# Second layer of a two-layer graph network: three whole one-hot buffers in turn for two half buffers, and a 2-column opening matmul

## Chip, core and metric

The kernel runs on one core of one Trainium2 chip. The metric is the device time of one execution in microseconds (us), as the median of several runs. In the code `pe` is TensorE, `dve` VectorE, `act` ScalarE, `pool` GpSimd and `sp` SyncE; PEld is TensorE's weight load. A trailing q (DVEq, PEldq) is an engine's instruction queue, which also carries out register work.

## What is computed

Two message-passing layers over 6250 nodes of 128 channels and 200,000 edges that are sorted by `dst`:

```python
h = relu(layernorm(x))
x = x + gnn0(h, edges, edge_attr, edge_weight)   # first layer: an MLP for each edge, summed by dst
h = relu(layernorm(x))
agg = segment_sum(h[src], dst)                   # second layer: a plain sum over edges
x = x + relu(relu((h + agg) @ W1 + b1) @ W2 + b2)
```

The targets follow dst = 6250 * u^2 with u uniform, so the lowest nodes have by far the most edges. An edge tile is 128 edges in a row of the sorted list; there are 1568 tiles. In the second layer `h` is split into three bf16 parts where rows are gathered, and is used as f32 where they are counted.

## The kernel before

The first layer (up to about 2100 us) isn't touched by the change. The sum of the second layer is made in two ways. The 2280 lowest nodes are cut into 228 windows of ten nodes (`NWIN`, `CW`), and for each window the kernel counts how many edges come from each source node: for a tile of 128 edges VectorE builds a one-hot of the source's row (`hot_src`, 128 x 128, compare with `iota_b`, line 1139) and a one-hot of the pair of target and source column (`hot_key`, 128 x 500, line 1142), and TensorE multiplies them into a 128 x 500 table of counts in PSUM (`p_c`, line 745). ScalarE moves the finished table out (line 587) and TensorE multiplies it with the nodes' features (`row_sums`, line 760). The edges of all other nodes are gathered row by row by GpSimd (line 470) and summed by TensorE (`sum_rows`, line 726); their 80 edge pairs run beside the counting.

The order is written out by hand. There are 19 batches (k = 0 to 18) of 12 windows (i = 0 to 11; window number k + 19 i, so i = 0 holds the nodes with most edges). In a batch, TensorE does for each i: `sum_rows` if i is 0, 3, 6 or 9; `count_window`, which opens the table with a matmul of zeros (line 739), runs the visits, and closes it with a 2-column matmul (line 749); then a slice of `row_sums` for the batch before (not for i = 11). VectorE does for each i: `pair_hots` if i is 0, 3, 6 or 9 (line 934); `window_hots` (lines 1139 and 1142); then, for i = 0, 3, 6, 9, `pair_sums` (line 1084), which waits until TensorE has done `sum_rows` of the same i. At the end of a batch VectorE does `add_rows` (line 1158), which waits for the last slice of `row_sums`.

The tiles of a window are worked off in visits of `VTS[i]` tiles: 8, 8, 6, 6, 6, 4, 4, 4, 4, 4, 4, 4 for i = 0 to 11. The number of visits is read from a table at run time; a window's last visit may cover tiles that hold none of its edges. A visit is two halves. Each half has a buffer of its own (tiles 0 to 3 and 4 to 7 of `hot_src` and `hot_key`), shared by all windows: VectorE waits on `c_hot_free`, fills a half and signals `c_hot`; TensorE waits on `c_hot`, multiplies the half and signals `c_hot_free`. Thus while TensorE reads one half, VectorE can fill the other.

Of the kernel before, what the change touches and what calls it, by code (L numbers as in the profile page):

```python
# [7 lines left out]
BF16 = mybir.dt.bfloat16  # L8
# [6 lines left out]
P = 128  # L15
# [41 lines left out]
CK = CW * TP  # L57
VTS = (8, 8, 6, 6, 6, 4, 4, 4, 4, 4, 4, 4)
VT = max(VTS)
VH = VT // 2  # L60
CB = 12
NCB = 19
SLOT = CB // RING
# [6 lines left out]
MAX_VISITS = -(-NTILE // min(VTS))  # L70
assert len(VTS) == CB and all(v % 2 == 0 for v in VTS) and NTILE < VISIT and VISIT * (NTILE + 1) < 2 ** 24

# [3 lines left out]
def gnn_program(nc, x, ea, ew, src, src_tiles, dst_tiles, dst_blocks, We1, be1, We2, be2, Wt, bt, Wn1, bn1, Wn2, bn2,  # L76
                W1, b1, W2, b2, out):
    ctx = ExitStack()
    with ctx:
        def sb(name, shape, dt=F32):  # L80
            return ctx.enter_context(nc.sbuf_tensor(name, shape, dt))

        def sem(name):
            return ctx.enter_context(nc.semaphore(name))
# [43 lines left out]
        CROW = CB * CW  # L128
        HOT = VT * (P + CK) // 2
        sizes = [EC, RING * BLK, RING * 2 * BLK, 2 * BLK]  # L130
# [16 lines left out]
        at += NT * CROW  # L147
        hot_src = arena[:, at:at + VT * P // 2].bitcast(BF16).rearrange("p (t c) -> p t c", t=VT)
        at += VT * P // 2
        hot_key = arena[:, at:at + VT * CK // 2].bitcast(BF16).rearrange("p (t c) -> p t c", t=VT)  # L150
        dst_t = sb("dst_t", [P, NTILE], I32)
# [27 lines left out]
        left = big[:, GT * D * NP3:GT * D * NP3 + GT * D].rearrange("p (t d) -> p t d", t=GT)  # L179
        ef = sb("ef", [P, 2, BLK])  # L180

        efs = [ef, arena[:, sum(sizes):sum(sizes) + 2 * BLK].rearrange("p (q c) -> p q c", q=2)]
# [104 lines left out]
        src_loaded = sem("src_loaded")  # L287
        c_hot = sem("c_hot")
        c_hot_free = sem("c_hot_free")
        c_built = sem("c_built")  # L290
# [316 lines left out]
        def _(pe):  # L607
# [121 lines left out]

            seen = pe.alloc_register("seen")  # L730
            pe.reg_mov(seen, 0)

            def count_window(k, i):

                entry = pe.value_load(win_row[0:1, bass.ds(k + i * NCB, 1)], min_val=0, max_val=VISIT * (NTILE + 1) - 1)
                visits = nc.s_assert_within((entry // VISIT + (VTS[i] - 1)) // VTS[i], 1, MAX_VISITS,
                                            skip_runtime_bounds_check_because="the entry's form")
                pe.wait_ge(c_moved, k * CB + i + 1)
                pe.matmul(p_c[i % 2], zeros[:, 0:P], zeros[:, :], start=True, stop=False, skip_group_check=True)
                with pe.Fori(0, visits):  # L740
                    used = pe.snap(seen, min_val=0, max_val=NWIN * MAX_VISITS * 2)
                    for h in (0, 1):
                        pe.wait_ge(c_hot, used + (h + 1))
                        for t in range(h * VH, h * VH + VTS[i] // 2):
                            m = pe.matmul(p_c[i % 2], hot_src[:, t, :], hot_key[:, t, :], start=False, stop=True,  # L745
                                          skip_group_check=True)
                        m.then_inc(c_hot_free, 1)
                    pe.reg_add(seen, seen, 2)
                pe.matmul(p_c[i % 2][:, 0:2], zeros[:, 0:P], zeros[:, 0:2], start=False, stop=True, skip_group_check=True)\  # L749
                  .then_inc(c_built, 1)  # L750
# [56 lines left out]
        def _(dve):  # L807
# [310 lines left out]

            seen = dve.alloc_register("seen")
            dve.reg_mov(seen, 0)  # L1120

            iota_v = iota_b[:, :].rearrange("p (a c) -> p a c", a=1)

            def window_hots(k, i):
# [6 lines left out]
                with dve.Fori(0, visits) as v:  # L1131
                    at = nc.s_assert_within(first + v * VTS[i], 0, NTILE - 1,
                                            skip_runtime_bounds_check_because="the last visit begins at a tile")
                    made = dve.snap(seen, min_val=0, max_val=NWIN * MAX_VISITS * 2)
                    n = VTS[i] // 2
                    for h in (0, 1):
                        dve.wait_ge(c_hot_free, made + (h + 1))
                        half_src = src_b_all[:, h * n:NTILE + VT][:, bass.ds(at, n)].rearrange("p (t a) -> p t a", a=1)
                        dve.tensor_tensor(hot_src[:, h * VH:h * VH + n, :], iota_v.to_broadcast([P, n, P]),  # L1139
                                          half_src.to_broadcast([P, n, P]), ALU.is_equal)  # L1140
                        for t in range(n):
                            m = dve.tensor_scalar(hot_key[:, h * VH + t, :], iota_k[:, :], win_off[:, bass.ds(win, 1)],  # L1142
                                                  key_all[:, h * n + t:NTILE + VT][:, bass.ds(at, 1)],
                                                  ALU.add, ALU.is_equal)
                        m.then_inc(c_hot, 1)
                    dve.reg_add(seen, seen, 2)

            dve.wait_ge(win_loaded, 16)
            dve.sem_inc(c_hot_free, 2)
            dve.sem_inc(c_moved, 2)  # L1150
# [92 lines left out]
```

## Time and profile before

| | us |
|---|---|
| median of 3 runs | 3265.5 (3261.2 to 3267.5) |
| the profiled execution | 3264.75 |
| its span from first to last instruction | 3262.9 |
| mean granted TensorE clock, share of 2.4 GHz | 0.87 |
| second layer, counting batches 0 to 18 | 2195.4 to 3198.9 |

Busy time is the sum over the whole span; a group of instructions has a line, an engine and an operation. A granted clock of 1.00 is 2.4 GHz, 0.50 is 1.2 GHz, and a value between them is a mixture of the two within the stretch. In the timeline a row is one run of like instructions: start, duration, engine, line, what it writes and reads, how many (x4), and in brackets the engine's idle time before it with what ended it. "issue" means that the profile shows nothing it waited for.

### The profile page before, as it was taken

What the parts mean: (1) busy time and instruction counts of PE and PEld (TensorE: products, weight loads), DVE (VectorE), ACT (ScalarE), POOL (GpSimd) and SP (SyncE); (2) the same over time, 40 slices, a digit from 0 to 9 for tenths busy, and PEclk for the clock granted to TensorE, in tenths of its full rate; (3) what the DMA queues carried; (4) which work ended last, traced back from release to release, by engine and by line L of the source; (5) the groups of instructions that cost most, each with busy time, mean ns of one, the idle gap of its engine ahead of it and who ended that gap; (6) DMA issues with size and microseconds to landing.
All of it is one profiled execution on the core that took longest, in us unless ns stands there. A gap on an engine that the chain in (4) does not pass through costs nothing.

```text
span 3262.9 us, 55219 instructions
## 1 busy us (share of the span) xinstructions
PE 2507.4 (77%) x15482; PEld 1659.5 (51%) x15483; DVE 1661.6 (51%) x3557; ACT 946.1 (29%) x941; POOL 2180.5 (67%) x2231
## 2 busy tenths in 40 slices
PE   3777787778878787878787777627788888888888
PEld 2555555555555565555555655522444454444445
DVE  5533333333333333333333333388877778777783
ACT  3333333333333333233333333231222222222221
POOL 2677777777777777777777777427566766666662
PEclk8888888888888888888889888657999898998999
DMA  5344444444444444444444444312222222222222
GB/s 175 112 128 129 129 127 129 130 125 129 128 131 124 131 125 130 127 130 129 128 129 129 129 129 129 62 71 68 57 60 59 67 61 61 64 60 66 60 66 63
DMA packets 185156, 341.45 MB, mean 105 GB/s; under 512 B 83611, under 2 KB 95388, under 8 KB 184960
## 3 DMA queue, kind: packets, MB, share of 16 engines
q0 software_dynamic: 80896, 165.82, 19.8%
q1 hardware_dynamic: 104162, 174.71, 15.3%
q14 instruction: 83, 0.68, 0.1%
q8 instruction: 15, 0.25, 0.0%
HBM read 329.06 MB, written 11.26 MB: 104 GB/s over the span
## 4 chain that ended last, share of the span: by engine, by line
POOL 29%; PE 23%; issue 21%; DVE 14%; DVEq 8%; DMA 4%; ACT 0%; POOLq 0%; SPq 0%; ACTq 0%; PEldq 0%
POOL big L470 29%; DVE arena L1142 6%; PE ps L655 5%; PE ps L666 5%; PE ps L745 4%; DMA big<-table,idx 4%; PE ps L760 2%; PE ps L646 2%; DVEq L1127 2%; DVE arena L1139 2%; DVE big L958 2%; DVEq L943 2%; DVEq L1142 1%; DVEq L1139 1%; PE ps L638 1%
## 5 line engine op out<-in xcount | busy, mean ns | idle before, releaser
L470 POOL DMA_INDIRECT big<-table,idx x2208 | 2157.1, 977 | 951.9 <-issue 671.5
L958 DVE TENSOR_TENSOR big<-ps,big 128x1024 f32<-128x1024 f32 x196 | 240.0, 1225 | 1250.5 <-DMA big<-table,idx 1247.1
L542 ACT ACTIVATE big<-big 128x1024 f32<-128x1024 f32 x196 | 207.2, 1057 | 1343.1 <-DVE big L958 1343.1
L745 PE MATMUL ps<-arena 128*128 128x500 bf16 x1416 | 416.1, 417 | 146.7 <-DVE arena L1142 145.6
L1142 DVE TENSOR_SCALAR arena<-iota_k,win_off,arena 128x500 bf16<-128x500 f16 x1416 | 500.3, 406 | 0.0
L666 PE MATMUL ps<-hot,big 128*128 128x64 f32 x3136 | 479.9, 307 | 7.6 <-DVE acc L951 7.6
L655 PE MATMUL ps<-wn1b,arena 128*128 128x128 f32 x1568 | 270.0, 343 | 258.3 <-DVE big L958 258.3
L666 PEld LDWEIGHTS ps<-hot,big 128*128 128x128 f32 x3136 | 461.0, 225 | 7.7 <-ACT big L542 7.7
L646 PE MATMUL ps<-arena,we 128*128 128x512 f32 x784 | 436.6, 684 | 3.9 <-ACT arena L532 3.9
L655 PEld LDWEIGHTS ps<-wn1b,arena 128*128 128x128 f32 x1568 | 249.1, 250 | 338.5 <-issue 333.5
L655 PE MATMUL ps<-wn1b,ef 128*128 128x128 f32 x1568 | 223.5, 301 | 172.1 <-DVE big L958 172.1
L655 PEld LDWEIGHTS ps<-wn1b,ef 128*128 128x128 f32 x1568 | 204.2, 210 | 258.7 <-DVE big L958 132.7
L1139 DVE TENSOR_TENSOR arena<-iota_b,arena 128x256 bf16<-128x256 f16 (+2 forms) x518 | 268.9, 519 | 130.6 <-PE ps L745 88.4
L745 PEld LDWEIGHTS ps<-arena 128*128 128x128 bf16 x1416 | 112.8, 102 | 391.5 <-DVE arena L1142 279.4
L638 PE MATMUL ps<-arena,we 64*128 64x512 f32 x784 | 237.6, 685 | 19.6 <-DMA arena<-in_ea 19.6
L587 ACT ACTIVATE arena<-ps 128x490 f32<-128x490 f32 x120 | 129.9, 1083 | 417.5 <-PE ps L749 409.3
L537 ACT ACTIVATE arena<-arena,cols 128x1024 f32<-128x1024 f32 x196 | 240.8, 1229 | 0.0
L532 ACT ACTIVATE arena<-ps,cols 128x1024 f32<-128x1024 f32 x196 | 215.6, 1100 | 53.5 <-PE ps L638 53.5
L587 ACT ACTIVATE acc<-ps 128x490 f32<-128x490 f32 x108 | 117.3, 1086 | 361.0 <-PE ps L749 349.1
L646 PEld LDWEIGHTS ps<-arena,we 128*128 128x128 f32 x784 | 150.0, 213 | 118.9 <-issue 112.6
L638 PEld LDWEIGHTS ps<-arena,we 64*128 64x128 f32 x784 | 63.7, 199 | 184.5 <-issue 164.7
L760 PE MATMUL ps<-arena,nodes 128*128 128x120 f32 x980 | 136.8, 287 | 1.2 <-ACT arena L587 1.2
(140 smaller groups left out, 1918.5 us busy)
## 6 DMA issues: line engine op xcount, KB each, us to landing
arena<-in_ew SPq DMA_DIRECT2D x196, 512.0 KB
arena<-in_ea SPq DMA_DIRECT2D x196, 256.0 KB, 2.8
big<-table,idx POOLq DMA_INDIRECT x2208, 2.5
table<-big SPq DMA_DIRECT2D x7, 672.0 KB, 3.0
idx<-in_src SPq DMA_DIRECT2D x276, 4.0 KB, 1.6
xs<-in_x SPq DMA_DIRECT2D x7, 448.0 KB, 8.3
table<-nodes SPq DMA_DIRECT2D x7, 448.0 KB, 2.5
out<-xs SPq DMA_DIRECT2D x7, 448.0 KB, 2.5
```

The source lines that it names most:

```text
L470: pool.indirect_dma_start(to(u, q, t), None, table, bass.IndirectOffsetOnAxis(ap=idx[:, u, at:at + 1], axis=0))\
L532: act.activation(hid[:, :, :].rearrange("p q c -> p (q c)"), p_hid2, ACT.Relu, bias=be1_c).then_inc(hid_made, 2)
L537: act.activation(v, v, ACT.Sigmoid, bias=bt_c, scale=wt_c).then_inc(tw_made, 2)
L587: act.activation(c_sums[half].rearrange("p a (i n) -> p i n a", i=CB)[:, i, :, :], p_c[i % 2].rearrange("p (n a) -> p n a", a=TP)[:, :, 0: ...
L638: pe.matmul(p_hid[q], we1[k, :], ea_s[k, u, :], start=True, stop=True).then_inc(hid_mm, 1)
L646: pe.matmul(p_ef[q], we2[:, :], hid[:, q, :], start=True, stop=True).then_inc(ef_mm, 1)
L655: i = pe.matmul(p_pre[q][:, t * D:(t + 1) * D], efs[m][:, q, t * P:(t + 1) * P], wn1b[:, :], start=True, stop=True)
L666: pe.matmul(p_agg[:, q, 0, :], msg[:, m, q, t, :], hot_f[:, m, q, t, :], start=(t == 0), stop=(t == TB - 1))
L745: m = pe.matmul(p_c[i % 2], hot_src[:, t, :], hot_key[:, t, :], start=False, stop=True, skip_group_check=True)
L958: dve.tensor_tensor(msg[:, u % 2, :, :, :].rearrange("p q t d -> p (q t d)"), p_pre2, rows[:, u, :, :, :].rearrange("p q t d -> p (q t d)" ...
L1139: dve.tensor_tensor(hot_src[:, h * VH:h * VH + n, :], iota_v.to_broadcast([P, n, P]), half_src.to_broadcast([P, n, P]), ALU.is_equal)
L1142: m = dve.tensor_scalar(hot_key[:, h * VH + t, :], iota_k[:, :], win_off[:, bass.ds(win, 1)], key_all[:, h * n + t:NTILE + VT][:, bass.ds( ...
```

## The change

Each batch position i now owns one of three buffers, number i % 3, and a buffer holds a whole visit. There are three `c_hot` and three `c_hot_free` semaphores, each with a counter of its own. `VTS` becomes 6, 5, 3, 5, 5, 4, 4, 4, 4, 4, 3, 3, and the buffers have room for 6, 5 and 4 tiles; two of the three `hot_key` buffers lie in memory that is free at that time (`dst_t`, `ef`). One VectorE instruction builds `hot_src` of a whole visit where there were two, one per half. The opening matmul of a window writes 2 columns of the table where it wrote 500.

```diff
-VTS = (8, 8, 6, 6, 6, 4, 4, 4, 4, 4, 4, 4)
+VTS = (6, 5, 3, 5, 5, 4, 4, 4, 4, 4, 3, 3)
+NHOT = 3
+HOT_TILES = [max(VTS[b::NHOT]) for b in range(NHOT)]
...
-            seen = pe.alloc_register("seen")
-            pe.reg_mov(seen, 0)
+            seen = [pe.alloc_register(f"seen{b}") for b in range(NHOT)]
+            for b in range(NHOT):
+                pe.reg_mov(seen[b], 0)
...
-                pe.matmul(p_c[i % 2], zeros[:, 0:P], zeros[:, :], start=True, stop=False, skip_group_check=True)
+                pe.matmul(p_c[i % 2][:, 0:2], zeros[:, 0:P], zeros[:, 0:2], start=True, stop=False, skip_group_check=True)
+                h = i % NHOT
                 with pe.Fori(0, visits):
-                    used = pe.snap(seen, min_val=0, max_val=NWIN * MAX_VISITS * 2)
-                    for h in (0, 1):
-                        pe.wait_ge(c_hot, used + (h + 1))
-                        for t in range(h * VH, h * VH + VTS[i] // 2):
-                            m = pe.matmul(p_c[i % 2], hot_src[:, t, :], hot_key[:, t, :], start=False, stop=True,
-                                          skip_group_check=True)
-                        m.then_inc(c_hot_free, 1)
-                    pe.reg_add(seen, seen, 2)
+                    used = pe.snap(seen[h], min_val=0, max_val=NWIN * MAX_VISITS)
+                    pe.wait_ge(c_hot[h], used + 1)
+                    for t in range(VTS[i]):
+                        m = pe.matmul(p_c[i % 2], hot_src[h][:, t, :], hot_key[h][:, t, :], start=False, stop=True,
+                                      skip_group_check=True)
+                    m.then_inc(c_hot_free[h], 1)
+                    pe.reg_add(seen[h], seen[h], 1)
...
-                    made = dve.snap(seen, min_val=0, max_val=NWIN * MAX_VISITS * 2)
-                    n = VTS[i] // 2
-                    for h in (0, 1):
-                        dve.wait_ge(c_hot_free, made + (h + 1))
-                        half_src = src_b_all[:, h * n:NTILE + VT][:, bass.ds(at, n)].rearrange("p (t a) -> p t a", a=1)
-                        dve.tensor_tensor(hot_src[:, h * VH:h * VH + n, :], iota_v.to_broadcast([P, n, P]),
-                                          half_src.to_broadcast([P, n, P]), ALU.is_equal)
-                        for t in range(n):
-                            m = dve.tensor_scalar(hot_key[:, h * VH + t, :], iota_k[:, :], win_off[:, bass.ds(win, 1)],
-                                                  key_all[:, h * n + t:NTILE + VT][:, bass.ds(at, 1)],
-                                                  ALU.add, ALU.is_equal)
-                        m.then_inc(c_hot, 1)
-                    dve.reg_add(seen, seen, 2)
+                    n, h = VTS[i], i % NHOT
+                    made = dve.snap(seen[h], min_val=0, max_val=NWIN * MAX_VISITS)
+                    dve.wait_ge(c_hot_free[h], made + 1)
+                    dve.tensor_tensor(hot_src[h][:, 0:n, :], iota_v.to_broadcast([P, n, P]),
+                                      src_b_all[:, bass.ds(at, n)].rearrange("p (t a) -> p t a", a=1).to_broadcast([P, n, P]),
+                                      ALU.is_equal)
+                    for t in range(n):
+                        m = dve.tensor_scalar(hot_key[h][:, t, :], iota_k[:, :], win_off[:, bass.ds(win, 1)],
+                                              key_all[:, t:NTILE + VT][:, bass.ds(at, 1)], ALU.add, ALU.is_equal)
+                    m.then_inc(c_hot[h], 1)
+                    dve.reg_add(seen[h], seen[h], 1)
```

## Rows read from the trace of the kernel before

**Rows 1.** Page, busy time, share of the span and instructions of each engine.

```profile
PE 2507.4 (77%) x15482; PEld 1659.5 (51%) x15483; DVE 1661.6 (51%) x3557; ACT 946.1 (29%) x941; POOL 2180.5 (67%) x2231
```

**Rows 2.** Stretches: bounds, length, busy by engine (PE, PEld, DVE, ACT, POOL), granted clock.

```profile
2195.40:2243.56 48.16, 27.68 (x114) 8.79 (x114) 41.39 (x111) 2.15 (x2) 36.86 (x35) 0.84 0.27 73
...
2643.28:2663.06 19.78, 14.91 (x77) 6.71 (x77) 16.18 (x44) 3.24 (x3) 13.59 (x13) 0.83 0.27 70
2663.06:2693.39 30.33, 27.05 (x214) 16.66 (x213) 23.18 (x69) 9.78 (x9) 19.24 (x20) 1.00 0.23 59
2693.39:2715.41 22.02, 16.60 (x77) 7.41 (x77) 16.61 (x45) 3.23 (x3) 13.38 (x13) 0.69 0.24 64
2715.41:2745.36 29.95, 27.05 (x214) 16.66 (x213) 23.42 (x71) 9.79 (x9) 19.46 (x20) 1.00 0.23 60
...
2849.80:2867.51 17.71, 11.87 (x77) 5.51 (x76) 16.10 (x44) 3.24 (x3) 13.21 (x12) 1.00 0.26 70
...
3155.08:3168.64 13.56, 11.29 (x70) 5.79 (x69) 12.07 (x34) 3.25 (x3) 10.51 (x11) 0.87 0.27 73
```

**Rows 3.** Groups by line and form: count, busy, mean ns of one, idle before.

```profile
L1142 DVE TENSOR_SCALAR arena<-iota_k,win_off,arena 128x500 bf16<-128x500 f16 x1416 | 500.3, 406 | 0.0
L745 PE MATMUL ps<-arena 128*128 128x500 bf16 x1416 | 416.1, 417 | 146.7 <-DVE arena L1142 145.6
L739 PE MATMUL ps<-zeros 1*128 1x500 bf16 x228 | 89.7, 393 | 12.6 <-issue 10.9 <-ACT acc L587 1.6
```

**Rows 4.** Waits: total us, times, longest.

```profile
DVE arena L1139 <- PE ps L745: 88.4, 107, 4.8
```

**Rows 5.** Timeline of batch 0: halves of four tiles, then of three.

```profile
2210.09 0.68 DVE L1139 TENSOR_TENSOR arena<-iota_b,arena 128x512 bf16<-128x512 f16 x1
2210.23 1.02 PE L745 MATMUL ps<-arena 128*128 128x500 bf16 x4 [0.98 <-DVE arena L1142]
...
2211.97 0.68 DVE L1139 TENSOR_TENSOR arena<-iota_b,arena 128x512 bf16<-128x512 f16 x1
...
2241.25 0.55 DVE L1139 TENSOR_TENSOR arena<-iota_b,arena 128x384 bf16<-128x384 f16 x1
2241.39 0.81 PE L745 MATMUL ps<-arena 128*128 128x500 bf16 x3 [0.62 <-DVE arena L1142]
2242.68 0.74 DVE L934 TENSOR_TENSOR hot<-ps,rel 128x256 bf16<-128x256 f32 x2
```

**Rows 6.** Timeline: VectorE waits for a half to come free, at either clock.

```profile
2520.66 1.02 PE L745 MATMUL ps<-arena 128*128 128x500 bf16 x4
2521.56 0.43 DVE L1139 TENSOR_TENSOR arena<-iota_b,arena 128x256 bf16<-128x256 f16 x1 [0.66 <-PE ps L745]
...
2559.09 2.68 PE L745 MATMUL ps<-arena 128*128 128x500 bf16 x6
2560.83 0.56 DVE L1139 TENSOR_TENSOR arena<-iota_b,arena 128x384 bf16<-128x384 f16 x1 [1.61 <-PE ps L745]
```

**Rows 7.** Timeline: the meeting in pair_sums and the next window's start.

```profile
2532.41 0.86 PE L726 MATMUL ps<-hot,big 128*128 128x64 bf16 x24
...
2533.86 0.59 DVE L1084 TENSOR_TENSOR acc<-ps,acc 128x64 f32 x2 [0.71 <-PE ps L726]
...
2535.41 0.43 DVE L1139 TENSOR_TENSOR arena<-iota_b,arena 128x256 bf16<-128x256 f16 x1 [0.96 <-PE ps L745]
```

**Rows 8.** Timeline: TensorE from one window's opening to the next.

```profile
2533.46 0.38 PE L739 MATMUL ps<-zeros 1*128 1x500 bf16 x1 [0.19 <-issue]
2533.77 1.02 PE L745 MATMUL ps<-arena 128*128 128x500 bf16 x4
2534.72 0.17 PE L749 MATMUL ps<-zeros 1*128 1x2 bf16 x1
2534.82 1.15 PE L760 MATMUL ps<-arena,nodes 128*128 128x120 f32 x8
```

**Rows 9.** Line L749: the 228 closing matmuls, first and last start.

```profile
L749 PE MATMUL ps<-zeros x228: 172/172/182, 2231.9 to 3198.9; 1*128 1x2 bf16 x114
```

More of the change, by code:

```diff
@@ L57 @@
 CK = CW * TP
-VTS = (8, 8, 6, 6, 6, 4, 4, 4, 4, 4, 4, 4)
+VTS = (6, 5, 3, 5, 5, 4, 4, 4, 4, 4, 3, 3)
 VT = max(VTS)
-VH = VT // 2
 CB = 12
+NHOT = 3
+HOT_TILES = [max(VTS[b::NHOT]) for b in range(NHOT)]
 NCB = 19
@@ L70 @@
 MAX_VISITS = -(-NTILE // min(VTS))
-assert len(VTS) == CB and all(v % 2 == 0 for v in VTS) and NTILE < VISIT and VISIT * (NTILE + 1) < 2 ** 24
+assert len(VTS) == CB and CB % NHOT == 0 and NTILE < VISIT and VISIT * (NTILE + 1) < 2 ** 24
 NP3 = 3
@@ L128, in gnn_program @@
         CROW = CB * CW
-        HOT = VT * (P + CK) // 2
+        HOT = (sum(HOT_TILES) * P + HOT_TILES[0] * CK) // 2
         sizes = [EC, RING * BLK, RING * 2 * BLK, 2 * BLK]
@@ L147, in gnn_program @@
         at += NT * CROW
-        hot_src = arena[:, at:at + VT * P // 2].bitcast(BF16).rearrange("p (t c) -> p t c", t=VT)
-        at += VT * P // 2
-        hot_key = arena[:, at:at + VT * CK // 2].bitcast(BF16).rearrange("p (t c) -> p t c", t=VT)
+        hot_src = []
+        for n in HOT_TILES:
+            hot_src.append(arena[:, at:at + n * P // 2].bitcast(BF16).rearrange("p (t c) -> p t c", t=n))
+            at += n * P // 2
         dst_t = sb("dst_t", [P, NTILE], I32)
@@ L180, in gnn_program @@
         ef = sb("ef", [P, 2, BLK])
+        key_homes = (arena[:, at:at + HOT_TILES[0] * CK // 2], dst_t[:, 0:HOT_TILES[1] * CK // 2],
+                     ef[:, :, :].rearrange("p q c -> p (q c)")[:, 0:HOT_TILES[2] * CK // 2])
+        hot_key = [home.bitcast(BF16).rearrange("p (t c) -> p t c", t=n) for home, n in zip(key_homes, HOT_TILES)]
         efs = [ef, arena[:, sum(sizes):sum(sizes) + 2 * BLK].rearrange("p (q c) -> p q c", q=2)]
@@ L287, in gnn_program @@
         src_loaded = sem("src_loaded")
-        c_hot = sem("c_hot")
-        c_hot_free = sem("c_hot_free")
+        c_hot = [sem(f"c_hot{b}") for b in range(NHOT)]
+        c_hot_free = [sem(f"c_hot_free{b}") for b in range(NHOT)]
         c_built = sem("c_built")
@@ L1117, in _ @@
             settle()
-            seen = dve.alloc_register("seen")
-            dve.reg_mov(seen, 0)
+            seen = [dve.alloc_register(f"seen{b}") for b in range(NHOT)]
+            for b in range(NHOT):
+                dve.reg_mov(seen[b], 0)
             iota_v = iota_b[:, :].rearrange("p (a c) -> p a c", a=1)
@@ L1133, in window_hots @@
                                             skip_runtime_bounds_check_because="the last visit begins at a tile")
-                    made = dve.snap(seen, min_val=0, max_val=NWIN * MAX_VISITS * 2)
-                    n = VTS[i] // 2
-                    for h in (0, 1):
-                        dve.wait_ge(c_hot_free, made + (h + 1))
-                        half_src = src_b_all[:, h * n:NTILE + VT][:, bass.ds(at, n)].rearrange("p (t a) -> p t a", a=1)
-                        dve.tensor_tensor(hot_src[:, h * VH:h * VH + n, :], iota_v.to_broadcast([P, n, P]),
-                                          half_src.to_broadcast([P, n, P]), ALU.is_equal)
-                        for t in range(n):
-                            m = dve.tensor_scalar(hot_key[:, h * VH + t, :], iota_k[:, :], win_off[:, bass.ds(win, 1)],
-                                                  key_all[:, h * n + t:NTILE + VT][:, bass.ds(at, 1)],
-                                                  ALU.add, ALU.is_equal)
-                        m.then_inc(c_hot, 1)
-                    dve.reg_add(seen, seen, 2)
+                    n, h = VTS[i], i % NHOT
[9 more added lines that the diff above has]
+                    dve.reg_add(seen[h], seen[h], 1)
             dve.wait_ge(win_loaded, 16)
-            dve.sem_inc(c_hot_free, 2)
+            for free in c_hot_free:
+                dve.sem_inc(free, 1)
             dve.sem_inc(c_moved, 2)
```

## The prediction

> **What bounds the kernel now.** First the busy shares [rows 1]: no engine is full, and the change touches only the second layer's counting batches, so the page's average says little. Next the stretches by batch [rows 2]. I cut each batch in two at TensorE's closing matmuls (L749; 228 of them, from 2231.9 to 3198.9 us [rows 9]): windows 0 to 2 ("head") and windows 3 to 11 ("rest"). The reader should see three things. The rest is even: 29.95 and 30.33 us, at full clock (1.00). The head swings from 17.71 to 22.02 us, and its granted clock with it, from 1.00 to 0.69; batches 4, 6, ..., 16 have a mean head of 19.6 and batches 5, 7, ..., 17 one of 22.1, the difference being the jump at the head of the loop over two batches. And TensorE is busy for only 14.91 of 19.78 us of a head, VectorE for 16.18: each waits for the other. The waits say how much the change could win at best: VectorE stood 88.4 us for a half buffer [rows 4], TensorE 145.6 us for one-hots [rows 3].
>
> Last the timeline, for prices. VectorE builds four tiles in 1.88 us (2210.09 to 2211.97) and three in 1.43 (2241.25 to 2242.68) [rows 5]; so 0.08 + 0.45 a tile, which makes five 2.33 and six 2.78. TensorE starts 0.14 after a build ends and needs 1.02 for four, 0.81 for three [rows 5]: 0.18 + 0.21 a tile at 2.4 GHz.
>
> **The part that decides: which buffer the next visit needs.** Before, any two halves that follow each other lie in different buffers, also within a window. After, a window has one buffer. Its second visit can't be built until TensorE has read the first to its end, and `pair_sums` and all later windows are queued behind that wait on VectorE; TensorE in turn waits for the visit. The price of one such turn is on record: at full clock TensorE began two tiles at 2520.66 and VectorE was released at 2521.56, 0.90 later; at half clock it began three at 2559.09 and VectorE restarted at 2560.83, 1.74 later [rows 6]. With the hand-over of 0.14 a turn costs 0.62 + 0.21 a tile, so 1.88 for six tiles, 1.67 for five, 1.25 for three; at half clock 3.14 for six.
>
> How often? I counted tiles per window from the reference's dst (first to last tile that holds one of its nodes). For the old VTS this gives 259 visits and 1416 tiles, the count in the trace [rows 3]. For the new one it gives 314 visits and 1362 tiles. So 86 visits are not the first of their window. They sit in the head: window 0 has 11, 5, 4, 4, 3, 3, 3 visits in batches 0 to 6 and two from then on, window 1 always two of five tiles, window 2 two of three (three in batch 0).
>
> **What is won in the rest (windows 3 to 11).** The opening matmul takes 0.31 us from its start to the first L745 [rows 8]; the closing one, which also writes 2 columns, holds up the next work for 0.10 (2534.72 to 2534.82) [rows 8]. I take that: 0.21 off each window where TensorE sets the pace, and nothing where VectorE does. The 54 tiles and 204 L1139 starts saved (518 halves against 314 visits) shorten VectorE, but in each group of three both engines meet in `pair_sums`: L1084 starts 0.59 after `sum_rows` ends (2532.41 + 0.86 to 2533.86), takes 0.59, and the next one-hot begins 0.96 later [rows 7]. The window after that meeting (4, 7, 10) is thus set by VectorE, and there a whole visit is worse than two halves: TensorE may start only when all tiles are built. Worked through, close to close, with the numbers above: windows 3 to 11 take 3.62, 4.33, 2.46, 3.19, 3.88, 2.24, 3.42, 3.21, 2.25, in all 28.6 us against 29.95 to 30.33. Gain 1.5 a batch. For example window 4: 0.59 until L1084 + 0.59 + 0.96 + 2.33 + 0.14 + 1.17 (five tiles to the close) less the 1.45 that window 3 takes from the same point is 4.33; the trace has 4.05 to 4.17 with halves. The lost wait therefore comes back as a longer hand-over, and only windows 5, 6, 8, 9, 10, 11 win.
>
> **What is lost in the head.** From the close of the batch before, at full clock, even batch: build of window 0 starts at 0.8 (0.5 before; VectorE now waits for the last `row_sums`), first visit built at 3.6, turn 1.88, second built at 8.3, close at 9.8. 0.75 of queue work (the same as before that L1084), L1084 0.59, then 0.96: window 1 starts at 10.6, is built at 12.9, turn 1.67, built again at 16.9, close at 18.2. Window 2 is ready on VectorE at 18.4, but TensorE has `row_sums` to do until 19.5; turn 1.25, built at 22.0, close at 22.9. The head before at clock 1.00 took 17.71 [rows 2]. So 5.2 more, like for like.
>
> The clock: before, heads at granted clock 0.83 took 19.78 [rows 2], so half clock costs 1.9 to 2.1 there; TensorE had stood idle on one-hots before each fall. After, it idles longer. As likeliest I let it cost the same 1.9, head 24.8; bounds 22.9 (never half) and 28.5 (half all through, turns and `row_sums` at that rate).
>
> **The sum**, against mean heads of before (19.6 even, 22.1 odd), with 1.5 for the rest taken off each time; three values: full clock / likeliest / half clock.
> - Batches 7 to 17: +1.8 / +3.7 / +7.4 each, eleven of them: 20 / 41 / 81.
> - Batch 18, whose head took 13.56 [rows 2] and where window 0 had one visit: 8 / 10 / 13.
> - Batches 4, 5, 6, a third visit in window 0 (2.78 + 1.88 = 4.7; 5.2; 5.9): 19 / 27 / 40.
> - Batches 2 and 3, four visits for three: 17 / 23 / 33. Batch 1, five for four: 13 / 16 / 22.
> - Batch 0, whose head took 48.16 [rows 2]: window 0 was closed at 2231.9 [rows 9], 1.88 for each half. After, 11 visits of 4.7 to 5.9, the first held until 2201.8 by `sum_rows`: close at 2251 / 2257 / 2263. With windows 1 and 2: 22 / 28 / 36.
> - Window 5 in batches 2 and 11: +0.8 each. Windows 10 and 11 hold four tiles seven times and take two visits of three there: 1.43 + 1.25 each, 19 in all. Together 20.
>
> In all +119 / +165 / +245. From 3264.75 this gives 3384 / 3430 / 3510. The three runs' median of 3265.5 is the same within 0.03%. Nothing else moves: GpSimd issues the same gathers and has room (13.59 us busy in a head of 19.78 [rows 2]), the index loads on SP follow `sum_rows` as before, and ScalarE moves the same tables.
>
> **Rivals.**
> (a) The waits are hidden and the kernel gets faster. VectorE could run ahead into the other two buffers; then a head would cost 1 us less (28 tiles for 30) and the rest 1.5 less, 19 x 2.5 = 48: 3217. For it speak the 88.4 us of waits [rows 4]. Against it: within a window there is no other buffer. It decides at the turn: 86 turns must cost less than 48 / 86 = 0.55 us each, and the shortest on record is 1.04 (0.90 + 0.14), for two tiles.
> (b) Full clock throughout: 3384. For it: in batch 0, with a pause of 0.9 us between halves, the matmuls stayed at 1.02 for four [rows 5], and one head ran at 1.00 [rows 2].
> (c) Half clock through the heads: 3510. For it: 0.69 in batch 9's head [rows 2], and pauses that grow from about 1 us [rows 5] to 3.2 (2.78 + 0.14 + 0.29). The Trainium skill, page "TensorE: Matmul & The Clock Gate", Part 1, puts it that the throttled state is the default and activity releases it; by that rule the serial heads would run at 1.2 GHz more than the old ones did. The trace agrees in direction: the fullest rests stand at 1.00 and the waiting heads at 0.69 to 0.84.
> (d) Gains and losses cancel, if heads cost no more than 1.5 us extra: 3265 +- 6.
>
> **How the numbers follow.** Chances: forecast 0.55, (b) 0.2, (c) 0.1, (a) 0.1, (d) 0.05. The range takes in the forecast, (b) with an error of 40 below it, and the lower half of (c): 3345 to 3480. A measurement of this kernel tells about 0.2% from no change. Faster 0.1, same 0.03, slower 0.87.
>
> **What the changed profile would show.** L1139 x314, L1142 x1362, L739 with L749's 172 ns. VectorE's wait for L745 up from 88.4 to some 180 us, in rows just ahead of second visits, 1.5 to 3 us each; heads of 23 to 28 us; batch 0's first close near 2257; rests of 28 to 29 us; and a granted clock in heads below 0.83. Wrong would be: second visits that start without a wait (then a), or rests that fall far below 28, which would mean that the meeting in `pair_sums` isn't what binds them.

## The result, and the profile after

| | before | after |
|---|---|---|
| median of 4 runs | 3263.35 us (3260.18 to 3267.50) | 3476.07 us (3474.09 to 3480.22) |
| the profiled execution | 3264.75 | 3480.22 |
| its span | 3262.9 | 3478.4 |
| mean granted clock | 0.87 | 0.823 |
| counting batches 0 to 18 | 1003.5 | 1213.3 |
| of that windows 0 to 2 of all batches | 426.1 | 635.7 |
| windows 3 to 11 of all batches | 577.4 | 577.6 |

The ratio is 1.0649, with an interval of 1.0634 to 1.0663. The forecast was 3430 with a range of 3345 to 3480: the direction and the place were right, and it was 46 us too low. The median lies 4 us inside the upper end of the range, and nearer to rival (c)'s 3510 (34 us) than to the forecast. The batches account for 209.8 us of the difference between the two profiled executions. Another 6.0 arise before the batches, where nothing was changed (they start at 2201.4 instead of 2195.4 us); that point lay between 2195 and 2206 in all the profiles of this study.

The page's busy shares, answering to [rows 1]: PE, PEld, DVE, ACT, POOL.

```profile
PE 2548.8 (73%) x15428; PEld 1717.7 (49%) x15429; DVE 1623.6 (47%) x3299; ACT 946.5 (27%) x941; POOL 2148.4 (62%) x2231
```

VectorE has 258 instructions fewer and 38 us less to do: 204 L1139 and 54 L1142, exactly what was counted. The work fell and the time rose, so the time is in waits. VectorE's wait for the buffer, answering to [rows 4] (total, times, longest; L1139 is now L1145 and L745 is L752):

```profile
DVE arena L1145 <- PE ps L752: 243.0, 86, 5.8
```

There were 107 waits of 0.8 us each. Now there are exactly 86, the number of visits that aren't the first of their window ("second visits" from here on), of 2.83 us each: 38 in window 0 of 3.02 us, 19 in window 1 of 2.44, 20 in window 2 of 3.44 and nine in windows 5, 10 and 11 of 1.43. The groups of L1145 and of the opening matmul:

```profile
L1145 DVE TENSOR_TENSOR arena<-iota_b,arena 128x512 bf16<-128x512 f16 (+3 forms) x314 | 230.7, 735 | 341.0 <-PE ps L752 243.0
...
L746 PE MATMUL ps<-zeros 1*128 1x2 bf16 x228 | 39.3, 172 | 11.3 <-issue 11.2
```

The stretches, answering to [rows 2] (bounds, length, busy by engine, granted clock): the head of batch 0, then head and rest of batch 8, then head and rest of batch 9.

```profile
2201.43:2285.11 83.68, 39.36 (x115) 11.68 (x115) 43.11 (x107) 2.15 (x2) 34.20 (x35) 0.52 0.16 42
...
2780.93:2804.77 23.84, 13.67 (x76) 6.56 (x75) 14.69 (x38) 3.26 (x3) 10.96 (x11) 0.78 0.19 50
2804.77:2834.06 29.29, 25.51 (x209) 17.90 (x209) 20.56 (x56) 9.78 (x9) 17.73 (x19) 0.95 0.22 58
2834.06:2863.95 29.89, 16.25 (x75) 7.48 (x75) 16.24 (x42) 3.23 (x3) 13.39 (x14) 0.69 0.19 50
2863.95:2892.44 28.49, 24.91 (x210) 17.41 (x209) 20.07 (x58) 9.79 (x9) 17.75 (x18) 0.96 0.23 60
```

In batch 9's head both TensorE and VectorE are busy for 16.2 of 29.9 us: each works while the other waits. The timeline of batch 8's head shows the turn itself (start, duration, engine, line, and in brackets the idle time before it):

```profile
2784.38 2.68 PE L752 MATMUL ps<-arena 128*128 128x500 bf16 x6 [2.12 <-DVE arena L1149]
2787.35 0.96 DVE L1145 TENSOR_TENSOR arena<-iota_b,arena 128x768 bf16<-128x768 f16 x1 [3.03 <-PE ps L752]
2790.29 2.68 PE L752 MATMUL ps<-arena 128*128 128x500 bf16 x6 [3.23 <-DVE arena L1149]
...
2794.80 1.23 PE L752 MATMUL ps<-dst_t,arena 128*128 128x500 bf16 x5
2796.33 0.82 DVE L1145 TENSOR_TENSOR arena<-iota_b,arena 128x640 bf16<-128x640 f16 x1 [2.03 <-PE ps L752]
```

TensorE starts six tiles at 2784.38, VectorE is released 2.97 later, and TensorE gets the second visit 2.94 after that, having stood idle for 3.23. Six tiles take 2.68 us here, which is half clock (the same 2.68 as in [rows 6]), while the five of window 1 take 1.23, at full clock.

### The profile page after: what moved, and what is told of

Its sections match the earlier page's. It is cut to its first block, busy times and chain, and to the rows that moved or that the text cites. A ratio compares the mean times of both kernels' runs of the same rounds, so it can differ in the third digit from the quotient of the medians.

```text
span 3478.4 us, 54413 instructions
## 1 busy us (share of the span) xinstructions
PE 2548.8 (73%) x15428; PEld 1717.7 (49%) x15429; DVE 1623.6 (47%) x3299; ACT 946.5 (27%) x941; POOL 2148.4 (62%) x2231
## 4 chain that ended last, share of the span: by engine, by line
PE 33%; POOL 27%; issue 18%; DVE 11%; DVEq 6%; DMA 4%; ACT 0%; POOLq 0%; SPq 0%; ACTq 0%; PEldq 0%
POOL big L476 27%; PE ps L752 10%; PE ps L767 6%; PE ps L661 5%; PE ps L672 5%; DMA big<-table,idx 3%; DVE arena L1149 3%; PE ps L652 2%; DVE dst_t L1149 2%; DVEq L1135 2%; PE ps L732 1%; DVE big L965 1%; DVEq L1145 1%; PE ps L644 1%; DVEq L1149 1%
## 5 line engine op out<-in xcount | busy, mean ns | idle before, releaser
L476 POOL DMA_INDIRECT big<-table,idx x2208 | 2125.0, 962 | 1200.7 <-issue 659.8
L652 PE MATMUL ps<-arena,we 128*128 128x512 f32 x784 | 445.2, 696 | 3.9 <-ACT arena L538 3.9
L661 PE MATMUL ps<-wn1b,arena 128*128 128x128 f32 x1568 | 262.4, 336 | 241.7 <-DVE big L965 241.7
L1145 DVE TENSOR_TENSOR arena<-iota_b,arena 128x512 bf16<-128x512 f16 (+3 forms) x314 | 230.7, 735 | 341.0 <-PE ps L752 243.0
L661 PE MATMUL ps<-wn1b,ef 128*128 128x128 f32 x1568 | 231.5, 309 | 176.3 <-DVE big L965 176.3
L661 PEld LDWEIGHTS ps<-wn1b,ef 128*128 128x128 f32 x1568 | 211.6, 217 | 263.1 <-issue 153.5
L752 PE MATMUL ps<-arena 128*128 128x500 bf16 x589 | 214.2, 516 | 161.0 <-DVE arena L1149 159.1
L752 PE MATMUL ps<-dst_t,arena 128*128 128x500 bf16 x433 | 129.3, 431 | 123.8 <-DVE dst_t L1149 123.8
L1149 DVE TENSOR_SCALAR arena<-iota_k,win_off,arena 128x500 bf16<-128x500 f16 x589 | 198.8, 405 | 0.0
L752 PEld LDWEIGHTS ps<-arena 128*128 128x128 bf16 x589 | 61.3, 120 | 275.0 <-DVE arena L1149 193.7
```

Source lines behind the costliest of these rows:

```text
L476: pool.indirect_dma_start(to(u, q, t), None, table, bass.IndirectOffsetOnAxis(ap=idx[:, u, at:at + 1], axis=0))\
L652: pe.matmul(p_ef[q], we2[:, :], hid[:, q, :], start=True, stop=True).then_inc(ef_mm, 1)
L661: i = pe.matmul(p_pre[q][:, t * D:(t + 1) * D], efs[m][:, q, t * P:(t + 1) * P], wn1b[:, :], start=True, stop=True)
L752: m = pe.matmul(p_c[i % 2], hot_src[h][:, t, :], hot_key[h][:, t, :], start=False, stop=True, skip_group_check=True)
L1145: dve.tensor_tensor(hot_src[h][:, 0:n, :], iota_v.to_broadcast([P, n, P]), src_b_all[:, bass.ds(at, n)].rearrange("p (t a) -> p t a", a=1) ...
L1149: m = dve.tensor_scalar(hot_key[h][:, t, :], iota_k[:, :], win_off[:, bass.ds(win, 1)], key_all[:, t:NTILE + VT][:, bass.ds(at, 1)], ALU.a ...
```

## The experiments

Eight kernels, each compared with the kernel before on the same chip. A ninth, the three buffers with the old `VTS`, has no time: it needs more on-chip memory than there is (its next buffer takes 4096 bytes where 2144 are left). So no run shows whole visits in turn with the old `VTS`. The table tells where their batches' time goes. A window's time runs from its predecessor's closing matmul to its own; the columns from window 0 on are sums over batches 1 to 18, in us. The last column holds all 19 batches.

| kernel | batch 0, windows 0 to 2 | window 0 | 1 | 2 | 3 to 11 | batches in all |
|---|---|---|---|---|---|---|
| before | 48.1 | 208.2 | 109.6 | 60.2 | 547.2 | 1003.5 |
| opener2 | 48.2 | 206.0 | 109.5 | 57.0 | 539.3 | 990.4 |
| wait_only | 90.2 | 340.4 | 134.6 | 112.5 | 555.1 | 1262.5 |
| halves_new_vts | 54.6 | 202.5 | 133.1 | 84.0 | 551.6 | 1057.1 |
| after | 83.7 | 300.4 | 147.5 | 104.2 | 549.4 | 1213.3 |
| alternate | 51.2 | 221.5 | 118.8 | 49.7 | 527.7 | 998.6 |
| three_big | 81.8 | 292.1 | 111.5 | 76.7 | 527.7 | 1117.0 |
| after_busy | 75.5 | 299.8 | 138.2 | 92.7 | 533.1 | 1168.0 |
| halves_busy | 48.0 | 218.2 | 107.3 | 55.9 | 532.8 | 992.3 |
| alternate_fit | 50.6 | 196.0 | 124.0 | 60.0 | 531.2 | 989.2 |

**opener2: the small opening matmul alone.**

```diff
-                pe.matmul(p_c[i % 2], zeros[:, 0:P], zeros[:, :], start=True, stop=False, skip_group_check=True)
+                pe.matmul(p_c[i % 2][:, 0:2], zeros[:, 0:P], zeros[:, 0:2], start=True, stop=False, skip_group_check=True)
```

> The kernel before, with the 2-column opening matmul alone. My step: the opener is on the path only where TensorE sets the pace (windows 3, 5, 6, 8, 9, 11 and part of 0 and 2), 0.21 us each, so 6 x 19 x 0.21 = 24 us faster, 3240 against 3263; rests of about 28.8 us for 30.0. Rival: TensorE is never the later one, then 3263, and rests stay at 30.0.

Measured: 3260.23 us against 3266.36, ratio 0.998 (0.9971 to 0.999).

```profile
L739 PE MATMUL ps<-zeros 1*128 1x2 bf16 x228 | 39.3, 172 | 12.8 <-issue 11.1 <-ACT acc L587 1.6
```

The matmul fell from 393 ns [rows 3] to 172, as in the changed kernel. The batches became 13.1 us shorter and the median only 6, where 24 were expected; the rests went to 29.6 us and not to 28.8. The per-window sums show where part of it goes: windows 0, 2, 3, 5, 6, 8, 9 and 11 gain between 1.6 and 3.6 us each, window 4 gives back 2.3 us and window 7 2.9. These two follow a `pair_sums` and wait for VectorE, so they take what their neighbours won. This part of the change is a small gain; the loss comes from the rest.

**wait_only: the wait of the changed kernel in the buffers of the old one.** Halves, old `VTS`, small opening matmul. In windows 0 to 2 VectorE waits for the half just built to be read, though its next one lies in the other buffer. It does so at the first half of a window too, where the changed kernel has another buffer free.

```diff
-                        dve.wait_ge(c_hot_free, made + (h + 1))
+                        dve.wait_ge(c_hot_free, made + (h + 1 + (i < 3)))
```

> The kernel before with the 2-column opener (3260 alone), same two half buffers, same tiles; only VectorE's wait is one higher in windows 0, 1 and 2: it waits until TensorE has read the half just before, as if there were one buffer. Theory: 75 such turns inside window 0, 19 inside window 1, 19 from window 1 to 2 (four tiles, 1.46 us at full and 2.3 at half clock) and 21 inside window 2 (three tiles, 1.25 and 1.88): 134 turns, 191 us at full and about 290 at half clock, on top of 3260: 3450 to 3550. Rival (VectorE's slack elsewhere in the batch absorbs the waits, and something else made the changed kernel slow): under 3350.

Measured: 3531.64 us against 3259.94, ratio 1.0828 (1.0808 to 1.0848). The kernel differs from opener2 by this one wait and is 271 us slower than it (272 than the kernel before), inside the 3450 to 3550 that were expected. VectorE's waits, and a turn at the start of a head:

```profile
DVE arena L1139 <- PE ps L745: 324.3, 213, 5.4
...
2730.80 1.85 PE L745 MATMUL ps<-arena 128*128 128x500 bf16 x4 [2.18 <-DVE arena L1142]
2732.95 0.69 DVE L1139 TENSOR_TENSOR arena<-iota_b,arena 128x512 bf16<-128x512 f16 x1 [2.20 <-PE ps L745]
```

The same ping-pong appears, also at half clock (1.85 us for four tiles against 1.02 [rows 5]). The sums rise where the wait was put (window 0 by 134 over opener2, window 1 by 25, window 2 by 56) and hardly beyond (windows 3 to 11 by 15.8, all of it in window 3, whose slice of `row_sums` the half clock still reaches).

**alternate: whole visits and the new `VTS`, without the turn.** Windows 0 to 2 change the buffer from visit to visit (window 0 between buffers 0 and 1, window 1 between 1 and 0, window 2 between 2 and 1). A step is thus two visits, also where one would do, which makes 1395 tiles for 1362.

```diff
+HOMES = ((0, 1), (1, 0), (2, 1)) + tuple((i % 3,) for i in range(3, 12))
...
-                    n, h = VTS[i], i % NHOT
-                    made = dve.snap(seen[h], min_val=0, max_val=NWIN * MAX_VISITS)
-                    dve.wait_ge(c_hot_free[h], made + 1)
+                    n = VTS[i]
+                    for j, h in enumerate(HOMES[i]):
+                        made = dve.snap(seen[h], min_val=0, max_val=NWIN * MAX_VISITS)
+                        dve.wait_ge(c_hot_free[h], made + 1)
```

> The changed kernel (whole visits, same tiles per visit, 2-column opener), but in windows 0, 1 and 2 the visits alternate between two of the three buffers (six, six and four tiles), so that no visit there waits for the one just before it; windows 0 to 2 are worked off in pairs of visits, 1395 tiles in all. Theory (the turn in one buffer is the loss): a build of 2.78 us for six tiles covers a turn of 1.88, so VectorE's wait for L745 falls from 243 us to under 90, heads to about 19.4 us from 27.6 in batches 7 to 18, batch 0's first close from 67.8 to about 41 us after its start: 3265 to 3310 in all. Rival (more and smaller visits, or whole hand-overs, are the loss): 3400 or more.

Measured: 3271.94 us against 3267.60, ratio 1.0019 (1.0008 to 1.0029). This is 204 us less than the changed kernel, although more tiles are built, and in the range expected.

```profile
DVE arena L1150 <- PE ps L754: 54.2, 35, 3.1
...
2664.92:2684.20 19.28, 14.29 (x76) 6.98 (x75) 15.70 (x43) 3.25 (x3) 11.89 (x12) 0.73 0.24 64
2684.20:2711.81 27.61, 24.00 (x209) 16.51 (x209) 19.49 (x55) 9.77 (x9) 17.71 (x18) 1.00 0.24 61
```

Batch 8's head takes 19.28 us instead of 23.84. The timeline shows VectorE starting the second visit (2668.99) 0.14 before TensorE starts the first (2669.13):

```profile
2666.20 0.96 DVE L1150 TENSOR_TENSOR arena<-iota_b,arena 128x768 bf16<-128x768 f16 x1 [0.90 <-issue]
2668.99 0.95 DVE L1150 TENSOR_TENSOR arena<-iota_b,arena 128x768 bf16<-128x768 f16 x1
2669.13 1.45 PE L754 MATMUL ps<-arena 128*128 128x500 bf16 x6 [2.47 <-DVE arena L1153]
```

`VTS`, the three buffers and the semaphores are kept; what changes is the buffer of the next visit, and with it that windows 0 to 2 go in pairs of visits, so that their loops turn less often. wait_only leaves the loops as they were. Together the two settle the cause: the wait alone brings the loss, and its removal takes nearly all of it back. Of the 54.2 us of waits that are left, 36.1 are 19 waits while TensorE is in window 1: window 1 begins in buffer 1, which window 0 used last, so that one turn a batch stays there. It also shows the rest without the loss, 27.61 us at clock 1.00 in batch 8 where the changed kernel had 29.29 at 0.95.

**halves_new_vts: the new `VTS` in the old half buffers.** The halves are 3+3, 3+2, 2+1, and the opening matmul is the small one.

```diff
-VTS = (8, 8, 6, 6, 6, 4, 4, 4, 4, 4, 4, 4)
-VT = max(VTS)
+VTS = (6, 5, 3, 5, 5, 4, 4, 4, 4, 4, 3, 3)
+VT = max(VTS) + max(VTS) % 2
...
-                        for t in range(h * VH, h * VH + VTS[i] // 2):
+                        for t in range(h * VH, h * VH + (VTS[i] + 1 - h) // 2):
...
+                        n, skip = (VTS[i] + 1 - h) // 2, h * ((VTS[i] + 1) // 2)
```

> The two half buffers of before, with the new numbers of tiles per visit (halves of 3+3, 3+2, 2+1, ...) and the 2-column opener: the same 314 visits and 1362 tiles as the changed kernel, without its three buffers. Theory (the second visit in the same buffer is what costs): no turns, so about 24 us for the opener and 54 x 0.45 = 24 us of VectorE's tiles gained, 110 more L1139 starts of 0.08 = 9 us lost: 3220 to 3245, faster than before. Rival (the 55 more visits cost by themselves, through loops and register work): slower than before, 3300 or more, near the changed kernel's 3476.

Measured: 3318.11 us, ratio 1.0146 (1.0127 to 1.0164), a clear miss: slower than before, as the rival said, but far from its 3476. Even with alternating buffers the new `VTS` costs 58 us over opener2, at windows 1 (+23.6), 2 (+27.0), 4 (+8.2) and 5 (+10.5); windows 0 and 7 give 8.8 back. VectorE's waits, and a stretch of the timeline with halves of one and two tiles:

```profile
DVE arena L1139 <- PE ps L745: 118.1, 136, 4.2
...
3124.59 0.28 DVE L1139 TENSOR_TENSOR arena<-iota_b,arena 128x128 bf16<-128x128 f16 x1
3125.29 0.81 PE L745 MATMUL ps<-arena 128*128 128x500 bf16 x3
3126.19 0.42 DVE L1139 TENSOR_TENSOR arena<-iota_b,arena 128x256 bf16<-128x256 f16 x1 [0.98 <-PE ps L745]
```

A half of one or two tiles is built in 0.5 to 1.0 us, and a turn takes 0.62 + 0.21 a tile, 0.8 to 1.25. So VectorE is done with the other buffer before this one is free. The cost of a turn is therefore the turn less what VectorE can build elsewhere meanwhile. Whole visits of six or five tiles (2.78 and 2.33) cover a turn where the buffers alternate (alternate); halves of two tiles don't. This explains a part only: the waits grew from 81.8 us in opener2 to 118.1, which is 36 of the 67 us by which the batches grew. Window 1 grew for another reason too. It now takes ten tiles in four halves for eight in two, by the prices of the prediction 1.06 us more work for VectorE in each batch, an estimate of 19 of its 23.6 us. The rest stays open.

**three_big: fewer turns.** The changed kernel with other sizes: 55 second visits instead of 86, and 1337 tiles. Window 1 gets one visit of eight tiles. Some of the one-hots lie in other free memory for that.

```diff
-VTS = (6, 5, 3, 5, 5, 4, 4, 4, 4, 4, 3, 3)
+VTS = (5, 8, 5, 5, 5, 4, 4, 4, 4, 4, 4, 4)
```

> The changed kernel with the tiles per visit 5, 8, 5, 5, 5, 4, 4, 4, 4, 4, 4, 4: window 1 always in one visit of eight, window 2 in one visit of five in 11 of 19 batches; 55 second visits for 86, 1337 tiles for 1362. Theory: window 1 falls from 147.5 us (sum of batches 1 to 18) to about 125, still above the 109.6 of two halves of four, since TensorE may start only when all eight are built; window 2 from 104 to about 80; windows 10 and 11 lose their 7 turns, 19 us less; window 0 about as before: 3400 to 3425. Rival (the price isn't tied to second visits): window 1 stays near 147 and the whole within 15 us of 3476.

Measured: 3388.43 us against 3267.60, ratio 1.0378 (1.0357 to 1.04), below the forecast.

```profile
DVE arena L1148 <- PE ps L755: 143.9, 55, 5.8
```

31 turns fewer, 99 us less waiting, 88 us less time. Window 1 had been expected at 125 us, since TensorE may start only when all eight tiles stand. It takes 111.5, about the 109.5 of two halves of four. TensorE does wait for the eight tiles (1.51 us in batch 8). But VectorE begins them 0.30 us before window 0 closes, where in opener2 it begins 0.82 after (means of batches 1 to 18), since it is done with window 0 while TensorE still reads a whole visit. That start pays for the hand-over, and what costs is the second visit.

**after_busy: the clock.** The changed kernel, with 4, 4 and 2 added matmuls after each visit of windows 0, 1 and 2. They are to fill TensorE's waits, and write to an unused bank.

```diff
+                    for _ in range((4, 4, 2)[i] if i < 3 else 0):
+                        pe.matmul(ps[:, 5 * BANK:5 * BANK + CK], iota_b[:, :], iota_k[:, :], start=True, stop=True,
+                                  skip_group_check=True)
```

> The changed kernel with extra matmuls on constant tiles into an unused bank after each visit of windows 0 to 2 (4, 4 and 2 of them), to fill TensorE's pauses; they add nothing to the result. Theory: half of what the heads lost beyond the full-clock sum is the clock: it goes from 0.64-0.84 in heads to near 1.00, heads from 24-31 us to 23.5-27, batch 0's first close from 67.8 us after its start to about 57, while the extra matmuls put at most 1.3 us on the path of a batch: 3400 to 3420. Rival (the clock isn't what the heads lose by): 3476 or 20 to 40 us more, heads as long as before with clock 1.00, or the clock unmoved.

Measured: 3436.28 us, ratio 1.0522 (1.0504 to 1.0539), 40 less than the changed kernel, and short of the 3400 to 3420 expected. The heads of batches 8 and 9:

```profile
2752.75:2776.95 24.20, 16.74 (x96) 8.29 (x95) 14.89 (x39) 3.25 (x3) 11.13 (x11) 0.91 0.17 45
...
2804.91:2833.96 29.05, 18.57 (x95) 9.04 (x95) 15.98 (x41) 3.22 (x3) 14.45 (x14) 0.82 0.19 51
```

In batches 1 to 18 the heads' granted clock was between 0.61 and 0.84; it is now between 0.77 and 0.93, and 40 us came back in spite of the work added. At least 40 of the 213 us thus hang on the clock. The other 173 stay with a clock in the heads that is about as high as before the change (mean 0.85, before 0.83); how much of them the added matmuls cost isn't known.

**halves_busy: the same filling in the old buffers.** opener2 with 2, 2 and 1 such matmuls after each half of windows 0, 1 and 2.

> The kernel before with the 2-column opener (3260 in its own run) and extra matmuls on constant tiles into an unused bank after each half of windows 0 to 2 (2, 2 and 1). They add nothing to the result. Theory of the clock: heads go from a granted clock of 0.83 to near 1.00 and from about 19.6 (even) and 22.1 us (odd) to about 18 and 20.5; the extra 0.42 us lie in TensorE's pauses of 0.86 between halves: 3225 to 3240, faster than both kernels. Rival (the extra matmuls land on the path, or the clock in heads costs little): 3260 to 3290.

Measured: 3258.07 us against 3267.60, ratio 0.9973 (0.9962 to 0.9984), where 3225 to 3240 were expected. Batches 8 and 9, heads:

```profile
2646.37:2664.73 18.36, 14.18 (x92) 6.94 (x91) 16.65 (x45) 3.25 (x3) 12.85 (x14) 1.00 0.30 77
...
2694.03:2716.95 22.92, 16.50 (x92) 7.83 (x91) 17.27 (x46) 3.24 (x3) 13.98 (x14) 0.85 0.25 66
```

The even heads now run at 1.00 throughout, yet their mean of 18.35 us is that of opener2 (18.27 in batches 8 to 16) at 0.95. Where opener2's heads ran at 1.00 too (batches 8, 14 and 16) they took 17.7, so the added matmuls cost 0.65 us a head: what the clock gave, they took. The odd ones stay at 0.79 to 0.85 from batch 5 on and became longer (mean 23.7, opener2 22.3). In them a pause at the head of the loop comes before the first added matmul; that it is why the filling fails there isn't shown.

**alternate_fit: an attempt at a better version.** alternate with sizes that need few empty tiles (1344 in all).

```diff
-VTS = (6, 5, 3, 5, 5, 4, 4, 4, 4, 4, 3, 3)
+VTS = (3, 4, 3, 5, 5, 4, 4, 4, 4, 4, 4, 4)
```

> The kernel with visits that alternate between two of the three buffers in windows 0 to 2, now with 3, 4, 3, 5, 5, 4, 4, 4, 4, 4, 4, 4 tiles per visit (pairs of 6, 8 and 6 in windows 0 to 2; 1344 tiles). Theory, by the windows' sums measured so far (batches 1 to 18): window 0 as with halves of three, 202 us, window 1 as with halves of four, 109, window 2 as with alternating visits of three, 50, batch 0's head 48, rests 555 as with single visits of 5 and 4 tiles: 965 us of batches for 1003.5 before: 3225 to 3238, 1% faster than before. Rival (the gains in single windows are lost again where the engines next meet): 3255 to 3270.

Measured: 3259.93 us against 3266.11, ratio 0.9979 (0.9966 to 0.9992). The rival was right: window 0 gains 10 us on opener2, windows 1 and 2 give back 14.5 and 3, window 10 another 6. By the table windows 1 and 2 are where my sum failed: 124.0 and 60.0 us, where I had put 109 and 50. Three of these kernels, opener2, halves_busy and this one, beat both the kernel before and the changed one, each by 0.2 to 0.3% and none by measurably more than another.

## Why the prediction was right, and where it was short

**The deciding step, the turn, was right in kind and number.** 86 waits were forecast and 86 are there; the rivals (a) and (d) are out, and so is (b), since no head ran at full clock. Wherever the second visit got another buffer, the loss was gone (alternate), and wherever the wait was put in by itself, it came (wait_only).

**The rest was right in sum, less so in its parts.** Forecast 28.6 us; batches 1 to 18 without second visits there took 28.5 to 29.6, mean 29.0. Windows 5, 6, 8, 9 and 11 came about as worked out (2.47, 3.30, 2.39, 3.52, 2.25). Window 3 took 4.9 for 3.62: the half clock of the head runs on into its slice of `row_sums`, which took 1.8 to 2.5 us where it takes 1.38 at full clock (batch 7, whose window 3 took 3.76). Windows 4, 7 and 10 were better than forecast: 3.95 for 4.33, 3.45 for 3.88, 2.77 for 3.21. Batch 9 shows which term of theirs was too high:

```profile
2864.06 2.28 PE L767 MATMUL ps<-arena,nodes 128*128 128x120 f32 x10
...
2866.18 0.86 PE L732 MATMUL ps<-hot,big 128*128 128x64 bf16 x24
2867.27 0.59 DVE L1091 TENSOR_TENSOR acc<-ps,acc 128x64 f32 x2 [1.68 <-PE ps L732]
...
2868.82 0.83 DVE L1145 TENSOR_TENSOR arena<-iota_b,arena 128x640 bf16<-128x640 f16 x1 [0.96 <-issue]
...
2871.30 1.23 PE L752 MATMUL ps<-dst_t,arena 128*128 128x500 bf16 x5 [1.34 <-DVE dst_t L1149]
2872.47 0.17 PE L756 MATMUL ps<-zeros 1*128 1x2 bf16 x1
```

`pair_sums` starts 0.23 us after `sum_rows` ends (2866.18 + 0.86 to 2867.27), where "0.59 until L1084" stood in the sum. It is 0.20 to 0.23 in windows 3, 6 and 9 of all batches, but for window 3 of batch 7 (0.42). From there to the close it went as worked out: 5.20 us for 0.59 + 0.96 + 2.33 + 0.14 + 1.17. So it wasn't the whole visit's hand-over that I had too high, but the wait before it, by 0.36 in each of the three windows. The two errors, window 3 and these, nearly cancel.

**The step that was mis-sized is the clock: "As likeliest I let it cost the same 1.9".** By the terms of the sum:

| term | full / likeliest / half | measured |
|---|---|---|
| batches 7 to 17 | 20 / 41 / 81 | 68 |
| batch 18 | 8 / 10 / 13 | 9 |
| batches 4 to 6 | 19 / 27 / 40 | 34 |
| batches 2 and 3 | 17 / 23 / 33 | 32 |
| batch 1 | 13 / 16 / 22 | 15 |
| batch 0 | 22 / 28 / 36 | 31 |
| second visits in windows 5, 10, 11 | 20 | 20 |
| sum | 119 / 165 / 245 | 210 |

In the row above the sum the forecast's 20 stands for the measured value too: a window 10 or 11 with a second visit took 2.7 to 2.8 us more (3.4 in batch 0) for the 2.68 forecast.

- The even heads are right in the mean: 23.83, 27.53, 26.27, 24.26, 23.00 and 24.28 us in batches 8 to 18, mean 24.9, forecast 24.8.
- The odd heads are not. 22.1 + 3.7 + 1.5 = 27.3 was forecast for them; batches 7, 9, ..., 17 took 29.9 to 31.1, mean 30.4. Six times 3.1 is 19 of the 27 us by which the first term was too low; another 7 are the rests, which won 0.9 us a batch for 1.5. The odd heads' clock was 0.63 to 0.70 (before 0.69 to 0.84), the even ones' 0.64 to 0.84. The timeline of batch 9's head starts with a pause:

```profile
2836.75 0.76 DVE L941 TENSOR_TENSOR hot<-ps,rel 128x256 bf16<-128x256 f32 x2 [2.96 <-issue]
2837.64 0.87 PE L732 MATMUL ps<-hot,big 128*128 128x64 bf16 x24 [3.41 <-DVE hot L941]
```

  At the loop's head VectorE stands idle for about 3 us, and TensorE waits for it. That pause was there before too (2.85 to 3.54 us, now 2.48 to 3.47) and was in the 22.1. It doesn't carry the surplus: window 0, where it lies, takes 3.7 us more in odd batches (7 to 17) than in even ones (8 to 16) both before (13.0 and 9.3) and after (15.5 and 11.8), and after the change its second visits run at half clock in even batches as well as in odd. The surplus stands in windows 1 and 2, together 14.9 us in odd and 13.2 in even batches (before 9.2 and 10.0). The second visit of window 1 ran at half clock in each of the batches 7, 9, ..., 17 (0.41 us from one matmul to the next, 0.21 at full clock), but of the even ones from 8 to 18 only in 10 and, for the most part, in 12. Why the half clock lasts longer in odd heads no run shows.
- Batch 0's window 0 closed 67.8 us after the batches began. Forecast were 2251, 2257 and 2263 us from a start at 2195.4, 61.6 for the likeliest and 67.6 for half clock. The granted clock was 0.52, so the half-clock value is the right one. I had held it for unlikely, since turns of 0.9 us had left the clock up in that batch [rows 5]. The turns here are three times as long. The term shows 31 and not 36, since the rest of this batch won 4.6 us (without its second visit) for 1.5, and the head grew by 35.5 for 37.5.
- Batches 2 to 6 lie between likeliest and half, at clock 0.61 to 0.67.

All in all the 86 waits took 243 us where I had said some 180. By the prices of the prediction they come to 140 us at full clock and to 226 at half. The 38 of window 0 took 3.02 each, nearly the 3.14 of six tiles at half clock; the 19 of window 1 took 2.44, between 1.67 and 2.72. The 20 of window 2 took 3.44, more than even half clock makes of three tiles (1.88): VectorE's wait there holds the slice of `row_sums` that TensorE does before it reads the first visit. The prediction counts that slice apart from the turn. Rival (c) was right about window 0 and its price too high, because the rests and about half of the matmuls of windows 1 and 2 ran at full clock.

How much the clock alone explains stays partly open. The full-clock sum was 119, the measured one 210, which leaves 91 for the clock; after_busy could give back only 40 of it, with heads at 0.77 to 0.93 and with its added matmuls in the way. The 91 also holds whatever else my sum had wrong. So 40 is shown and 91 is argued. The trace speaks for much more than 40. Of the 649 counting matmuls in windows 0 to 2, 475 began at half clock (327 of 342 in window 0), each 0.20 us longer than at full clock; that makes 95 us, an estimate. In after_busy 183 did, 37 us. That most of the 95 lie on the path is argued from the two engines' taking turns. The Trainium skill, page "TensorE: Matmul & The Clock Gate", Part 1, has it that idling throttles the engine and activity releases it. The trace agrees: heads at 0.61 to 0.84 in batches 1 to 18, and at 0.77 to 0.93 once matmuls are added in the gaps.

**The opening matmul** was taken as 0.21 us off each window that TensorE leads. opener2 puts it at 13.1 us in the batches, 0.06 a window, and 6 in the median. Only window 5 came near 0.21 (0.20 a batch); windows 3, 6, 8, 9 and 11, where I had also counted it, won 0.09 to 0.13, and windows 4 and 7 lost 0.13 and 0.16.

## What to carry to other kernels

Count the buffers that the inner loop's next iteration sees, not those that exist: three buffers, one per outer item, are a single buffer while the loop over one item's pieces runs. The price of a turn is the reader's time plus both hand-overs, less what the builder can build elsewhere meanwhile; so buffers must alternate from piece to piece, and a piece must take longer to build than a turn takes. Where the sum has turns much longer than any in the old trace, don't take the old stretch's mixture of clocks as the likeliest: here the part that consists of turns, window 0, ran at half clock nearly throughout.

## What the runs showed of the hardware

- Pauses cost twice. A turn of six tiles took 2.97 us from TensorE's start to VectorE's release, of which 2.68 are matmuls that take 1.45 at full clock (alternate). Pauses of 2.12 and 3.23 us stood before the two visits at half clock in batch 8, and half clock lengthens the turn that follows.
- Filling pauses with needless matmuls lifted the granted clock (in the heads of batches 1 to 18 from 0.61-0.84 to 0.77-0.93) and paid where TensorE's matmuls stood in the turn (40 us), but not in the kernel with halves (2 us below opener2, within what a measurement tells).
- At the head of the loop over two batches VectorE stands idle for about 3 us (2.96 in batch 9, put down to "issue"), and TensorE with it, waiting for VectorE's one-hots (3.41). After `pair_sums` it idles 0.96 us before a window's first one-hot (batch 9, [rows 7]); in that time its queue does the register load of `window_hots` (L1135, 0.30 us) and register arithmetic.
- Two columns are enough to open a table of 500: 172 ns for 393 in opener2. The Trainium skill, page "PSUM — Partial Sum Buffer", "The four PSUM rules", says why: a starting matmul clears the `has_written` bits of the whole bank that it writes to, whichever of its columns it touches. No trace here shows these bits.
